# Eight gather buffers, and the expert results gathered one token tile per expert tile while the last layer's first stages are spread over the last expert tiles

**Profile.** One profiled execution on the slowest core, in us unless ns is written; L12 is line 12 of the kernel. 1 busy time (PEld: TensorE's weight loads), 2 busy tenths in 40 slices (PEclk: granted clock), 3 DMA queues, 4 the chain that ended last, 5 costly groups with the idle time before them and its releaser, 6 DMA issues.

```text
span 1031.9 us, 22239 instructions
## 1 busy us (share of the span) xinstructions
PE 896.8 (87%) x7744; PEld 390.2 (38%) x7744; DVE 850.7 (82%) x1200; ACT 669.0 (65%) x1296; POOL 448.8 (43%) x603
## 2 busy tenths in 40 slices
PE   4988899999999999999999999987859799796666
PEld 3443223223223223223223223222346577564554
DVE  6589999999999999999999999956465647647573
ACT  0222689889889889889889889878424145353112
POOL 2043698321121457447425752484538401234462
PEclk9999899999999999999999999999889899897888
DMA  7391000033110110110111220200012253252121
GB/s 184 106 136 49 19 10 7 13 98 93 33 32 7 32 32 7 34 31 7 33 32 35 62 85 8 68 6 6 2 36 93 71 165 123 81 155 68 57 76 47
DMA packets 93039, 57.72 MB, mean 56 GB/s; under 512 B 51382, under 2 KB 88086, under 8 KB 92950
## 3 DMA queue, kind: packets, MB, share of 16 engines
q1 hardware_dynamic: 80886, 43.46, 16.4%
q0 software_dynamic: 7552, 11.35, 3.5%
q10 hardware_dynamic: 4512, 1.67, 0.8%
HBM read 28.64 MB, written 22.54 MB: 50 GB/s over the span
## 4 chain that ended last, share of the span: by engine, by line
PE 43%; issue 13%; ACT 12%; DVE 12%; POOL 11%; DMA 4%; ACTq 2%; SPq 1%; DVEq 0%; POOLq 0%
PE ps L700 12%; ACT prob L1158 11%; PE ps L643 7%; PE ps L669 6%; PE ps L897 3%; PE ps L578 2%; PE ps L923 2%; DVE mxp L1437 2%; PE ps L589 2%; DMA yg<-y_slots,slots 1%; PE ps L982 1%; SPq L391 1%; DMA d_raw<-down_w 1%; PE ps L553 1%; POOL xt L2018 1%
## 5 line engine op out<-in xcount | busy, mean ns | idle before, releaser
L1437 DVE TENSOR_REDUCE mxp<-ps 128x2 f32<-128x1024 f32 x512 | 595.9, 1215 | 8.8 <-PE ps L643 7.3
L1158 ACT ACTIVATE prob<-ps 128x512 f32<-128x512 f32 x1024 | 552.9, 595 | 75.5 <-PE ps L669 40.4
L700 PE MATMUL ps<-prob,vp 128*32 128x256 f32 x4096 | 330.1, 394 | 25.1 <-ACT prob L1158 11.8
L643 PE MATMUL ps<-kst,qst 48*128 48x512 f16 x1024 | 200.9, 390 | 10.8 <-DVE mxp L1437 10.4
L669 PE MATMUL ps<-qst,kst 50*128 50x512 f16 x1024 | 199.9, 383 | 7.3 <-DMA qst<-nmp 3.9
L700 PEld LDWEIGHTS ps<-prob,vp 128*32 128x32 f32 x4096 | 81.4, 108 | 189.7 <-ACT prob L1158 103.3
L643 PEld LDWEIGHTS ps<-kst,qst 48*128 48x128 f16 x1024 | 49.2, 93 | 224.4 <-issue 160.8
L669 PEld LDWEIGHTS ps<-qst,kst 50*128 50x128 f16 x1024 | 89.1, 94 | 51.9 <-ACT prob L1158 19.5
L2036 POOL TENSOR_TENSOR att_u<-o_x,rec 128x256 f32<-128x256 f32 x16 | 10.1, 633 | 133.1 <-DVE rec L1461 132.9
L2013 POOL DMA_DIRECT2D qst<-nmp x120 | 62.4, 527 | 4.5 <-POOL nmp L1990 4.4
L1987 POOL TENSOR_SCALAR nms<-nmT 128x32 f32<-128x32 f32 x16 | 4.8, 297 | 122.0 <-DVE nmT L1448 116.7
(11 more groups left out here) (307 smaller groups left out, 1179.6 us busy)
## 6 DMA issues: line engine op xcount, KB each, us to landing
xg<-x_slots SPq DMA_DIRECT2D x46, 128.0 KB, 2.2
y_slots<-ysb SPq DMA_DIRECT2D x46, 128.0 KB, 1.9
x_slots<-zero SPq DMA_DIRECT2D x10, 512.0 KB, 3.0
att_t<-att_u SPq DMA_DIRECT2D x248, 8.0 KB, 1.8
qst<-q_parts SPq DMA_DIRECT2D x96, 32.0 KB, 1.9
kst<-k_parts SPq DMA_DIRECT2D x24, 128.0 KB, 5.8
gu_raw<-gu_stage POOLq DMA_DIRECT2D x4, 704.0 KB, 4.5
x<-x SPq DMA_DIRECT2D x4, 512.0 KB, 9.4
```

The source lines that it names most:

```text
L643: last = nc.tensor.matmul(ps[:, 2 * p + b, :], qst[rows, g, a, P * j:P * (j + 1)], kst[rows, GP * g + a, CH * m:CH * (m + 1)], start=True, ...
L700: last = nc.tensor.matmul(ps[VW * k:VW * (k + 1), 7, own], vp[:, g, t, k, :], prob[:, t % 2, k, own], start=t == 0 and half == 0, stop=t = ...
L1158: nc.scalar.activation(prob[:, t % 2, k, :], ps[:, banks[(G * t + k) % len(banks)], :], ACT.Exp, scale=exp_scale).then_inc(p_s, 1)
L1437: nc.vector.tensor_reduce(own, ps[:, 2 * p:2 * p + 2, :], AX.X, ALU.max).then_inc(mx_read, 1)
```

**Starting point.**

| what | before |
|---|---|
| median of 3 runs | 1031.79 us |
| the profiled execution's span | 1031.9 us |
| PE busy | 896.8 us, 87% |
| DVE busy | 850.7 us, 82% |
| ACT busy | 669.0 us, 65% |
| POOL busy | 448.8 us, 43% |
| chain that ended last, by engine | PE 43%, issue 13%, ACT 12%, DVE 12%, POOL 11%, DMA 4% |
| share of the chain on `yg<-y_slots,slots` (DMA) | 1% of the span |
| POOL, 32 indirect gathers | 32.1 us busy, mean 1003 ns, 49.5 us idle just before them |

**Reference program.**

```python
# layer 0, feed-forward: top 2 of 8 experts of each token, and a shared expert
out = silu(x @ gw) * (x @ uw) @ dw           # each expert; kernel: only on its own tokens
moe_out = sum over experts of combine[:, e] * out
x = x + gb * (moe_out + silu(x @ s_gate_w + s_gate_b) * (x @ s_up_w + s_up_b) @ s_down_w + s_down_b)
...
# layer 1, attention: X = Z[:, :32, :], Y = Z[:, 32:, :]   (Z = h, 8 x 256 x 256)
U = einsum('ij,bjn->bin', B_l, X);  W = einsum('ij,bjn->bin', C_l, X)
att = relu(einsum('bdn,bdm->bnm', U, W));  att[:, 255, 255] = 0
X_out = X + einsum('ij,bjm->bim', A_l, einsum('bdn,bnm->bdm', X, att))
Y_out = Y + r_l * einsum('bdn,bnm->bdm', Y, att)
x = x + ga * concatenate([X_out, Y_out], axis=1)      # ga, gb, h as in the layer norm above
# layer 1, feed-forward
x = x + gb * (h @ bw.T + bias)                        # bw = sign(w) * mean|w| of each row
```

**Patch.**

- `yg` has eight buffers and not four. GpSimd waits for the use of the gather eight before and not four before. The two choices of a token tile share one semaphore.
- VectorE adds one token tile in each expert iteration: group 0 in iterations 35 to 38, group 1 in 39 to 42, group 2 in 44 to 47, where it added two in one iteration (37, 38, 41, 42, 46, 47).
- The pieces of the last layer are moved to other iterations. `l1_uw` goes from 41 to 40, `l1_scores` from 42 to 41, `l1_xa` from 44 to 42, `l1_a` and `l1_attend(0)` from 45 and 44 to 43, the turn of group 1 from 46 to 45, `l1_attend(1)` from 47 to 46; the turn of (3, 0), which stood behind the loop, goes into iteration 47.
- Products write other PSUM banks (6 and 7 in place of 1 and 5 for group 2's attention and for every feed), and the transposes behind the loop stand ahead of waits for the feed's add.
- The order of GpSimd's gathers and deviations follows; the adds of `gsd` wait for the binarised weights; `mean_weights` and `gated_identity` stand in earlier iterations.

```diff
 YB = 3
+YG = 8
 ZERO_TILES = 4
...
         ysb = at("ysb", [P, YB, D], F32, q_reg + 4096)
-        yg = at("yg", [P, 4, D], F32, q_reg + 7168)
+        yg = at("yg", [P, YG, D], F32, q_reg + 7168)
...
         y_out = [sem(f"y_out{n}") for n in range(YB)]
-        yg_in = [sem(f"yg_in{n}") for n in range(4)]
+        yg_in = [sem(f"yg_in{n}") for n in range(YG // 2)]
         yg_used, xsd_s = sem("yg_used"), sem("xsd_s")
...
             return n, slice(P * (i - TILES[0] * n), P * (i - TILES[0] * n + 1))
+
+        ATTEND_BANKS, LATE_BANKS = ((1, 5), (1, 5), (6, 7)), (6, 7)
...
                 pe.wait_ge(ux_s, 1)
-                pe.wait_ge(hc_s, 2)
                 for n, w_sb in enumerate((BT_sb, CT_sb)):
-                    last = nc.tensor.matmul(ps[0:DX, 5, D * n:D * (n + 1)], w_sb[:], ux[:], start=True, stop=True)
+                    last = nc.tensor.matmul(ps[0:DX, 7, D * n:D * (n + 1)], w_sb[:], ux[:], start=True, stop=True)
                 last.then_inc(uw_ps, 1)
...
                 for n in range(KT):
-                    last = nc.tensor.matmul(ps[:, 1, D * n:D * (n + 1)], uu[:, P * n:P * (n + 1)], ww[:], start=True, stop=True)
+                    last = nc.tensor.matmul(ps[:, 7, D * n:D * (n + 1)], uu[:, P * n:P * (n + 1)], ww[:], start=True, stop=True)
                 last.then_inc(s1_ps, 1)
...
                 pe.wait_ge(att_z, 1)
+                pe.wait_ge(hc_s, 2)
                 for k in range(KT):
...
-            def l1_product(d, right, done):
-                for half, bank in enumerate((1, 5)):
+            def l1_product(d, right, done, banks):
+                for half, bank in enumerate(banks):
                     for i in range(2):
...
                 pe.wait_ge(hc_s, (2, 4, 8)[d])
-                l1_product(d, att3, za_ps)
+                l1_product(d, att3, za_ps, ATTEND_BANKS[d])
...
                 pe.wait_ge(hc_s, (6, 10, 12)[d])
-                l1_product(d, bwT, f_ps)
+                l1_product(d, bwT, f_ps, LATE_BANKS)
...
                 if i == 40:
+                    l1_uw()
                     pe.wait_ge(bwT_s, 1)
...
                 if i == 41:
-                    l1_uw()
+                    l1_scores()
                 if i == 42:
-                    l1_scores()
-                if i == 44:
                     l1_xa()
+                if i == 43:
+                    l1_a()
                     l1_attend(0)
                 if i == 45:
-                    l1_a()
-                if i == 46:
                     pe.wait_ge(za_s, 2)
                     l1_turn(2, 1)
+                if i == 46:
+                    l1_attend(1)
                 if i == 47:
-                    l1_attend(1)
+                    pe.wait_ge(za_s, 4)
+                    l1_turn(3, 0)
...
-            pe.wait_ge(za_s, 4)
-            l1_turn(3, 0)
+            pe.wait_ge(yv_s, TS)
             l1_feed(0)
+            l1_turn(2, 2)
             pe.wait_ge(f_s, 2)
-            l1_turn(2, 2)
             l1_attend(2)
+            l1_turn(3, 1)
             pe.wait_ge(za_s, 6)
-            l1_turn(3, 1)
             l1_feed(1)
...
                 end_turn(0, h)
-            pe.wait_ge(f_s, 4)
             l1_turn(3, 2)
...
                 end_product(0, h, att3, za_ps)
+            pe.wait_ge(f_s, 4)
             l1_feed(2)
...
                 act.wait_ge(s1_ps, 1)
-                nc.scalar.activation(att[:].rearrange("p k m -> p (k m)"), ps[:, 1, :], ACT.Relu).then_inc(relu_s, 1)
-
-            def beside_tile(i):
-                if i == 40:
-                    l1_modulate(2, 0)
+                nc.scalar.activation(att[:].rearrange("p k m -> p (k m)"), ps[:, 7, :], ACT.Relu).then_inc(relu_s, 1)
+
+            for i in range(2):
+                input_rounded(i)
+            for i in range(TS + 2):
                 if i == 42:
...
                     l1_modulate(2, 1)
-
-            for i in range(2):
-                input_rounded(i)
-            for i in range(TS + 2):
                 if i < TS:
...
                     leave_tile(i - 2)
-                beside_tile(i)
+                if i == 41:
+                    l1_modulate(2, 0)
...
-            def binarise():
+            def mean_weights():
...
                 then(nc.vector.tensor_scalar(alpha[:], alpha[:], 1.0 / D, None, ALU.mult))
+
+            def binarise():
+
                 then(nc.vector.tensor_scalar(bw[:], w1_sb[:], 0.0, 2.0, ALU.is_ge, ALU.mult))
...
                 for j in tiles:
+                    dve.wait_ge(yg_in[j], 32 * (d + 1))
                     for k in range(2):
                         m = gather_of(d, j, k)
-                        dve.wait_ge(yg_in[m % 4], 16 * (m // 4 + 1))
                         if k:
...
                         t = TPC * d + j
-                        nc.vector.scalar_tensor_tensor(x[:, t, :], yg[:, m % 4, :], share[:, t, k:k + 1], x[:, t, :],
+                        nc.vector.scalar_tensor_tensor(x[:, t, :], yg[:, m % YG, :], share[:, t, k:k + 1], x[:, t, :],
                                                        ALU.mult, ALU.add).then_inc(yg_used, 1)
...
                 dve.wait_ge(uw_ps, 1)
-                nc.vector.tensor_copy(uu[:], ps[0:DX, 5, 0:D])
-                nc.vector.tensor_copy(ww[:], ps[0:DX, 5, D:2 * D]).then_inc(uw_s, 1)
+                nc.vector.tensor_copy(uu[:], ps[0:DX, 7, 0:D])
+                nc.vector.tensor_copy(ww[:], ps[0:DX, 7, D:2 * D]).then_inc(uw_s, 1)
...
-            def add_product(d, half, ready, done):
+            def add_product(d, half, ready, done, banks):
...
                 xs = x_cols(d * TPC + 2 * half, 2)
-                nc.vector.tensor_tensor(xs, xs, ps[:, (1, 5)[half], :], ALU.add).then_inc(done, 1)
+                nc.vector.tensor_tensor(xs, xs, ps[:, banks[half], :], ALU.add).then_inc(done, 1)
...
                     nc.vector.tensor_tensor(x[:, 1, :], x[:, 1, :], ps[:, 1, D:2 * D], ALU.add).then_inc(za_s, 1)
-                    add_product(d, 1, za_ps, za_s)
+                    add_product(d, 1, za_ps, za_s, ATTEND_BANKS[d])
                     dve.wait_ge(axa_ps, 1)
...
                     for half in range(2):
-                        add_product(d, half, za_ps, za_s)
+                        add_product(d, half, za_ps, za_s, ATTEND_BANKS[d])
                 dve.wait_ge(za_s, 2 * d + 2)
...
                 for half in range(2):
-                    add_product(d, half, f_ps, f_s)
+                    add_product(d, half, f_ps, f_s, LATE_BANKS)
...
                 if i == 20:
+                    mean_weights()
+                if i == 21:
                     binarise()
...
                     leave_bw()
+                if i == 28:
+                    gated_identity()
+                if i == 35:
+                    gathered(0, (0,))
+                if i == 36:
+                    gathered(0, (1,))
                 if i == 37:
-                    gathered(0, (0, 1))
+                    gathered(0, (2,))
                 if i == 38:
-                    gathered(0, (2, 3))
+                    gathered(0, (3,))
                     statistics(2, 0)
                 if i == 39:
+                    gathered(1, (0,))
                     normalise(2, 0)
+                    first_tokens()
                 if i == 40:
-                    first_tokens()
-                    gated_identity()
+                    gathered(1, (1,))
+                    leave_uw()
                 if i == 41:
-                    leave_uw()
-                    gathered(1, (0, 1))
+                    gathered(1, (2,))
                 if i == 42:
-                    gathered(1, (2, 3))
+                    gathered(1, (3,))
+                    attention_right()
+                    leave_xa()
+                if i == 43:
                     statistics(2, 1)
-                if i == 43:
-                    attention_right()
+                    attend(0)
+                if i == 44:
+                    gathered(2, (0,))
                     normalise(2, 1)
-                if i == 44:
-                    leave_xa()
                 if i == 45:
-                    attend(0)
+                    gathered(2, (1,))
                     statistics(3, 0)
                 if i == 46:
-                    gathered(2, (0, 1))
+                    gathered(2, (2,))
                     normalise(3, 0)
+                    attend(1)
                 if i == 47:
-                    gathered(2, (2, 3))
+                    gathered(2, (3,))
                     statistics(2, 2)
-                    attend(1)
...
             pool.wait_ge(gb1_s, 1)
+            pool.wait_ge(bw_s, 1)
             for c in range(NC):
...
                         m = gather_of(d, j, k)
-                        if m >= 4:
-                            pool.wait_ge(yg_used, m - 3)
+                        if m >= YG:
+                            pool.wait_ge(yg_used, m - YG + 1)
                         nc.gpsimd.indirect_dma_start(
```

(23 more changed lines are left out.)

**Effect.** Faster: a run takes 2.6% less time than it did.

The changed kernel took 1005.26 us (median of 4 runs, 1004.84 to 1006.14) against 1031.68 us for the kernel before: a ratio of 0.974, with a 95% interval of 0.9718 to 0.9762. It is 26.4 us faster. The direction was forecast, the size was not: 1019 us was predicted, with a range of 1010 to 1028 us.

What follows compares the result with a forecast made beforehand. From 911.87 us on, no engine's work alone was the bound: expert loop and last layer hang on each other, with waits for landings. Savings of 6 + 1 + 2 + 4 = 13 us gave 1019 us, range 1010 to 1028 us.

Steps and rivals of the forecast that it cites:

- The change acts from the first gather on: Whole kernel: the effect begins at 911.87 us, where gathers begin, leaving about 120 us to the end; nothing credited earlier.
- Only waits for landings come back behind the first gather; 6 us in the loop, 1 us for the first feed product: From 911.87 us: adds, statistics and products stay; about half of four landing waits (12.6 us) returns, plus 1 us.
- Behind the loop about 6 us: After the expert loop: 2 us from transposes ahead of the feed's add, 4 us with the fifth landing wait (2.78 us).
- Transposes ahead of the feed's add give about 2 us: Behind the expert loop: putting transposes before the wait for the feed's add saves about 2 us.
- It is the eight buffers that take the waits away: Gathers: eight buffers put the first group in flight before VectorE asks; five landing waits, 15.4 us together, stood in the chain.
- Products moved into the loop hold up the expert tiles, to about 1036 us: Iterations 43 and 46: two products up to 6.35 us against some 8 us given back; chance of slower 0.05.

**Why the prediction had the direction and half of the size.**

**The main cause has two parts: the last layer stopped waiting for gathered tiles and its pieces moved up beside the expert tiles (16.8 us from the first gather to the end, 120.0 to 103.2 us), and GpSimd's adds of `gsd` no longer block VectorE's binarise of the last layer's weights in the middle of the expert loop (7.4 us from the first expert result to the first gather, 83.5 to 76.1 us, of which a run shows 5.6 us).** Together these are 24.2 of the 29.1 us by which the two profiled executions differ (the medians differ by 26.4 us). The other 4.9 us lie in the unchanged front and are not the change's: 2.5 us of them are two VectorE instructions that a GpSimd instruction held in one execution and not in the other. In both parts some of the gain is TensorE's clock, which fell while it was held up: it was busy 1.7 us less in the first stretch and 2.7 us less in the second for the same matmuls.

- **"The change acts from the first gather on": wrong, the step that failed.** The prediction took the added wait of GpSimd for the binarised weights as order without a price and summed nothing ahead of 911.87 us. In the kernel before, the three `tensor_scalar` of the binarise, one of 128x512 and two of 128x256 elements, took 2.55 and 4.65 us beside GpSimd adds of 2.38 us each, and 0.41 and 0.61 us in the changed kernel, where the adds come later. With that wait alone taken out of the changed kernel it took 1016.45 us and 5.6 us came back between the first expert result and the first gather. With GpSimd's adds cut into quarters beside the binarise, and still no wait, it took 1006.86 us, not to be told from the 1005.26 us of the changed kernel. The last 1.8 us of the 7.4 us were not tried; the binarise also got an iteration to itself. The price was in the trace of the kernel before, in iteration 20 of the expert loop, in the chain that ended last; the prediction read that trace from 900 us on.
- **"Only waits for landings come back behind the first gather; 6 us in the loop, 1 us for the first feed product": right in size, in kind only in part.** From the first gather to the last expert result the stretch went from 56.4 to 49.5 us, 6.9 us, against 6 and 1 us in the sum. But either half of the gather remedy alone brought this stretch down further, to 48.6 us (eight buffers) and 46.7 us (one tile per iteration), and with one tile per iteration VectorE's waits for landings fell only from 11.7 to 9.8 us. What fell was TensorE's wait for the tensors of the expert tiles, that for `hl` from 10.7 to 1.4 us there and to 1.5 us in the changed kernel, and the granted clock rose from 0.86 to 0.94 and 0.93. The 6.35 us that the prediction took for a product of 16 matmuls were no fixed price either: they ran at a granted clock of 0.58, and in the changed kernel such a product took 3.69 us at 1.00 and 6.77 us at 0.54.
- **"Behind the loop about 6 us" (2 us for the order of transposes, 4 us with the last landing): undersized.** It was 9.9 us, 63.6 to 53.7 us from the last expert result to the end. The order behind the loop is not the reason (next point); how much is left to do there is. The second group's attention add ended at 950.4 us and not at 978.9 us, 1.3 us and not 10.6 us behind the start of the last result's copy (949.1 and 968.3 us), because the pieces ahead of it moved up by one or two expert tiles. With either half of the gather remedy alone, and the pieces where they were, this stretch still took 59.5 and 61.2 us; with the pieces moved, on eight or four buffers, 53.7 and 55.3 us. The pieces were not moved alone.
- **"Transposes ahead of the feed's add give about 2 us": not seen.** With the old order, waits and banks behind the loop the last result to the end took 52.7 us, no longer than the 53.7 us of the changed kernel.
- **"It is the eight buffers that take the waits away": half right.** Eight buffers alone on the kernel before gave 12 us (1020.68 us, 120.0 to 108.1 us behind the first gather). One gathered tile per iteration alone, on four buffers, gave 12 us too (1021.45 us, 107.9 us). They do the same work, so they don't add: with the whole schedule four buffers needed 104.2 us and eight 103.2 us. The schedule of pieces gives the last 4 us or so (107.9 to 104.2 us, both on four buffers), which is little beside the 2.7 us by which identical code varies here.
- **"Products moved into the loop hold up the expert tiles, to about 1036 us": its mechanism is there, small.** On four buffers with one tile per iteration, the stretch from the first gather to the last expert result took 46.7 us with the pieces where they were and 48.9 us with them moved, 2.2 us more (near the noise) and not 12.7 us, while the stretch behind it fell by 5.9 us (61.2 to 55.3 us). Against the kernel before, VectorE's waits for ScalarE ahead of `hdt` from 900 us on fell from 16.6 to 6.6 us, as the views of waits show.

Before, then after (engine, line, what for: us in all, times, longest; from 900 us to the end):

```profile
DVE hdt L1682 <- ACT sgt L1215: 16.6, 11, 4.7
DVE x L1738 <- DMA yg<-y_slots,slots: 11.7, 13, 1.8
PE ps L911 <- DVE hl L1686: 10.7, 2, 5.8
```

```profile
DVE hdt L1683 <- ACT sgt L1219: 6.6, 5, 2.0
DVE x L1742 <- DMA yg<-y_slots,slots: 5.1, 3, 2.0
DVE xh L1324 <- POOL rs L1956: 4.7, 3, 2.2
PE ps L914 <- DVE hl L1687: 1.5, 2, 0.9
```

A wait that grew is VectorE's for the deviation of the layer norm on GpSimd (4.7 us, 0.6 us before).

**What to carry to other kernels.**

When a diff adds a wait that no data asks for, look at what ran side by side there before, and compare the time of the same instruction form across the whole trace: a `tensor_scalar` of 2.55 us where it takes 0.41 us elsewhere is a price that no idle time of its engine shows. If such work can't be moved, cutting the GpSimd instruction into quarters gave nearly the same here (77.5 against 76.1 us from the first expert result to the first gather). The same price is still paid in the changed kernel: near the end a VectorE add of a gathered tile, 0.48 us as a rule, took 1.86 us beside a GpSimd add, and 2.35 us in the kernel before. And two remedies for one wait are not to be summed: try each alone, and take each away from the whole.

**What was not expected of the hardware.**

- A VectorE `tensor_scalar` of 128x2 elements took 0.37 us beside a GpSimd add and 0.17 us without one; with four times as many, shorter adds it took 0.77 us once, and one of 128x32 took 2.43 us and not 0.18 us beside a GpSimd multiplication. Size is no shield against this block, while a `tensor_reduce` (0.67 us in both) and the `tensor_tensor` that read PSUM (0.41 us) ran beside the same adds at their usual time.
- The same adds in 16 pieces beside the binarise took GpSimd 12.22 us against 9.54 us in four; how much of these 2.7 us is taking turns with VectorE and how much the larger count was not separated.
- A block of VectorE costs TensorE more than its length. In the stretch from the first expert result to the first gather the granted clock was 1.00 in the four kernels where the binarise did not block or only in short pieces (75.9 to 77.5 us), 0.98 with the adds not held back (81.7 us), and 0.94 to 0.96 in the three with the old code there (83.5 to 85.7 us).
- The first expert result left PSUM between 823.5 and 828.7 us in eight kernels that do the same up to there. 2.5 us of the 4.9 us between the kernel before and the changed one stand where VectorE and GpSimd met or missed each other at 798 us; what sets the rest is open.
